# Expert weights in column sections on one queue, mask work behind the norm's powers, and a reordered head of an eight-core transformer kernel

## The edit

W1 comes in four sections of 256 columns, all experts together, laid out by the host so that each of the eight transfers is contiguous in a partition (4 KB); SyncE issues all of them, sections 0 and 1 right after the first tile's band is read back, 2 and 3 between the second tile's transfers. The first late pack and the first bias row move from GpSimd's queue to SyncE's, ahead of the experts. The mask is loaded last, and GpSimd converts it after the two powers of the FFN's norm. The split bias b1 is written earlier. In the head: the identity is loaded apart from the other constants and the query pack before them; VectorE clears half of one tile ahead of the statistics and the other half later; the tails of the first band come from a product of their own in the bank of the keys; keys are multiplied ahead of the clip products; one of ScalarE's bias additions moves behind the band copies. Two hunks with declarations of semaphores are left out.

```diff
@@ -53,8 +53,8 @@
 WIDE = (BIT_EPS / 127.0) ** 2
-PARTS_LOADED = (2, 4, 6, 8)
-EXPERTS_BY_POOL = PARTS_LOADED[0]
+SECTIONS, PIECES = 4, 2
+SECTION = E * C * I // SECTIONS
 WAIT_FOR_QUERIES = 1
@@ -144,7 +144,7 @@
 POOL_ORDER = steps("""
-    ffn_stats 0, gelu 0, ffn_stats 1, ffn_out 0, l1_stats 0, l1_in 0, gelu 2, ffn_out 1, l1_stats 1, l1_in 1, scores 26, x3_stats 0, x3_stats 1
+    ffn_stats 0, gelu 0, ffn_stats 1, mask 0, ffn_out 0, l1_stats 0, l1_in 0, gelu 2, ffn_out 1, l1_stats 1, l1_in 1, scores 26, x3_stats 0, x3_stats 1
 """)
@@ -185,7 +185,7 @@
         w1_mem, wf_mem = sb("w1_mem", [P, E * C * I]), sb("wf_mem", [P, IC * D])
-        w1, wf = w1_mem[:, :].rearrange("p (e c i) -> p e c i", e=E, c=C), wf_mem[:, :].rearrange("p (i d) -> p i d", i=IC)
+        w1, wf = w1_mem[:, :].rearrange("p (n e c i) -> p n e c i", n=SECTIONS, e=E, c=C), wf_mem[:, :].rearrange("p (i d) -> p i d", i=IC)
         setup_at, pack_at = {}, {}
@@ -386,19 +386,15 @@
-        def load_expert(engine, e, half):
-            at = slice(half * I // 2, (half + 1) * I // 2)
-            signal = w1_started if half == 0 and e < EXPERTS_BY_POOL else w1_loaded[half]
-            engine.dma_start(w1[:, e, :, at], w1_in[e][:, at].rearrange("(c p) i -> p c i", p=P)).then_inc(signal, 16)
-
-
         @block.sync
...
             sp.dma_start(X[:, 0, :], tile(x, 0)).then_inc(x_loaded[0], 16)
-            sp.dma_start(const_mem[:, :], consts).then_inc(const_loaded, 16)
-            for n in ("q", "c", "k"):
+            sp.dma_start(ident, consts[:, 0:P]).then_inc(ident_loaded, 16)
+            load_pack("q")
+            sp.dma_start(const_mem[:, P:], consts[:, P:]).then_inc(const_loaded, 16)
+            for n in ("c", "k"):
                 load_pack(n)
@@ -425,8 +421,12 @@
             load_pack("v")
+            sp.wait_ge(b1_zeroed, 1)
+            for i in range(PARTS):
+                sp.wait_ge(b1_split, 2 * i + 1)
+                sp.dma_start(b1_parts[ROWS * i:ROWS * i + E, :], b1_cut[:, i, :]).then_inc(b1_ready, 16)
             sp.wait_ge(zeros_made, 3)
-            sp.wait_ge(rel1_zeroed, 1)
+            sp.wait_ge(rel1_zeroed, 2)
             sp.wait_ge(scr_zeroed[1], 16)
@@ -446,36 +446,38 @@
-            def load_experts(slot):
-                for section in range(PARTS_LOADED[slot], PARTS_LOADED[slot + 1]):
-                    load_expert(sp, section % E, section // E)
+            def load_experts(section, piece):
+                at, n = section * SECTION, SECTION // PIECES
+                sp.dma_start(w1_mem[:, at + piece * n:at + (piece + 1) * n], w1_in[section][:, piece * n:(piece + 1) * n]).then_inc(w1_loaded[section], 16)
             write_probs(0)
+            read_band(0)
             write_probs(1)
-            read_band(0)
             read_band(1)
+            sp.dma_start(late_mem[:, 0:LATE_FIRST], late[:, 0:LATE_FIRST]).then_inc(late_loaded[0], 16)
+            sp.dma_start(rows[:, 0, :], rows_in[0:D].partition_broadcast(P)).then_inc(rows_loaded[0], 16)
+            for section in range(2):
+                for piece in range(PIECES):
+                    load_experts(section, piece)
+            write_probs(2)
+            load_experts(2, 0)
+            read_band(2)
+            load_experts(2, 1)
+            write_probs(3)
             for half in range(2):
...
             sp.wait_ge(pool_consts, 2)
-            load_experts(0)
-            for m in range(T):
-                sp.dma_start(mask_u8[:, m, :], tile(mask, m)).then_inc(mask_loaded, 16)
-            sp.wait_ge(b1_zeroed, 1)
-            for i in range(PARTS):
-                sp.wait_ge(b1_split, 2 * i + 1)
-                sp.dma_start(b1_parts[ROWS * i:ROWS * i + E, :], b1_cut[:, i, :]).then_inc(b1_ready, 16)
-            write_probs(2)
-            load_experts(1)
-            read_band(2)
-            write_probs(3)
+            load_experts(3, 0)
             read_band(3)
-            load_experts(2)
+            load_experts(3, 1)
             sp.dma_start(rows[:, 1:, :].rearrange("p r d -> p (r d)"), rows_in[D:].partition_broadcast(P)).then_inc(rows_loaded[1], 16)
...
             sp.dma_start(late_mem[:, LATE_FIRST:], late[:, LATE_FIRST:]).then_inc(late_loaded[1], 16)
+            for m in range(T):
+                sp.dma_start(mask_u8[:, m, :], tile(mask, m)).then_inc(mask_loaded, 16)
             for u in range(T):
@@ -497,12 +499,11 @@
             Gp.memset(rel0[:, 0, :, :], 0.0).then_inc(zeros_made, 1)
-            pool.wait_ge(const_loaded, 16)
-            Gp.tensor_copy(step_mem[:, :].rearrange("p (m i) -> p m i", i=R), step_blocks.unsqueeze(2).broadcast_to([P, BLOCKS + 1, R])).then_inc(steps_spread, 1)
             pool.wait_ge(ones_made, 3)
...
                 deviation(u)
-            pool.wait_ge(xn_ready, T)
+            pool.wait_ge(const_loaded, 16)
+            Gp.tensor_copy(step_mem[:, :].rearrange("p (m i) -> p m i", i=R), step_blocks.unsqueeze(2).broadcast_to([P, BLOCKS + 1, R])).then_inc(steps_spread, 1)
             Gp.memset(rel0[:, 1, :, :], 0.0).then_inc(zeros_made, 1)
@@ -530,22 +531,10 @@
                     pool.wait_ge(b1_split, 2 * i + 2)
-            for written in w_written[:C]:
-                pool.wait_ge(written, 16 * RG)
-            pool.dma_start(late_mem[:, 0:LATE_FIRST], late[:, 0:LATE_FIRST]).then_inc(late_loaded[0], 16)
-            pool.dma_start(rows[:, 0, :], rows_in[0:D].partition_broadcast(P)).then_inc(rows_loaded[0], 16)
-            for e in range(EXPERTS_BY_POOL):
-                load_expert(pool, e, 0)
             pool.wait_ge(rows_loaded[0], 16)
...
             Gp.tensor_tensor(XB[:, :, :], X[:, :, :], rows[:, BO0:BO0 + 1, :].broadcast_to([P, T, D]), ALU.add).then_inc(xb_ready, 1)
-            pool.wait_ge(mask_loaded, 16 * T)
-            Gp.tensor_scalar(mask_add[:, :, :], mask_u8[:, :, :], MASKED, None, ALU.mult).then_inc(pool_order, 1)
-            pool.wait_ge(pool_order, 1)
-            for u in range(T):
-                Gp.affine_select(out=mask_add[:, u, :], in_=mask_add[:, u, :], compare_op=ALU.is_ge, fill=MASKED,
-                                 base=TILE[u] * P, pattern=[[-1, S]], channel_multiplier=1).then_inc(mask_ready, 1)
@@ -566,6 +555,13 @@
                     add_row(FB, FN, BF_, t).then_inc(fb_ready, 1)
+                elif step == "mask":
+                    pool.wait_ge(mask_loaded, 16 * T)
+                    Gp.tensor_scalar(mask_add[:, :, :], mask_u8[:, :, :], MASKED, None, ALU.mult).then_inc(pool_order, 1)
+                    pool.wait_ge(pool_order, 1)
+                    for u in range(T):
+                        Gp.affine_select(out=mask_add[:, u, :], in_=mask_add[:, u, :], compare_op=ALU.is_ge, fill=MASKED,
+                                         base=TILE[u] * P, pattern=[[-1, S]], channel_multiplier=1).then_inc(mask_ready, 1)
                 elif step == "l1_in":
@@ -600,15 +596,13 @@
                 A.activation(q_plain[:, 0, of_tile(u)], bank(Q_BANK[u][0])[:, 0:P], ACT.Identity, bias=setup("bq")[:, 0:1]).then_inc(q_sbuf, 1)
-                if u == 0:
-                    add_bias_to_steps(range(1))
...
             copy_band(0)
-            add_bias_to_steps(range(1, G))
+            add_bias_to_steps(range(G))
             act.wait_ge(scr_zeroed[0], 16)
@@ -722,7 +716,7 @@
             V.memset(v1[:, :, :, :], 0.0).then_inc(v1_zeroed, 1)
-            V.memset(rel1[:, 1, :, :], 0.0).then_inc(rel1_zeroed, 1)
+            V.memset(rel1[:, 1, 0:KPAD // 2, :], 0.0).then_inc(rel1_zeroed, 1)
             for u in range(T):
@@ -739,8 +733,12 @@
                 for o in range(C):
-                    dve.wait_ge(band_copied, C * u + o + 1)
-                    last = bank(BAND_BANK[u][o])[:, 0:D].rearrange("p (r h) -> p r h", h=H8)[:, BAND:BAND + 1, :]
+                    if u == 0:
+                        dve.wait_ge(tail_psum, o + 1)
+                        last = bank(K0_BANK[o])[:, 0:H8].unsqueeze(1)
+                    else:
+                        dve.wait_ge(band_copied, C * u + o + 1)
+                        last = bank(BAND_BANK[u][o])[:, 0:D].rearrange("p (r h) -> p r h", h=H8)[:, BAND:BAND + 1, :]
                     V.tensor_tensor(band[:, u, o, BAND:JB, :], last.broadcast_to([P, JB - BAND, H8]),
@@ -754,15 +752,16 @@
                 V.tensor_tensor(k0[:, own, :], chunks(bank(K0_BANK[half])), k0_add[:, own, :], ALU.add).then_inc(k0_ready[half], 1)
+            after(V.tensor_tensor(mx_cut, setup("clip_last"), setup("clip_first"), ALU.subtract))
             keep_queries(0)
-            after(V.tensor_tensor(mx_cut, setup("clip_last"), setup("clip_first"), ALU.subtract))
-            V.tensor_tensor(mx_clip.rearrange("p (h d) -> p h d", h=H8), mx_cut.unsqueeze(1).broadcast_to([P, H8, ROWS]),
-                            of_head.unsqueeze(2).broadcast_to([P, H8, ROWS]), ALU.mult).then_inc(mx_ready, 1)
             dve.wait_ge(const_loaded, 16)
...
             keep_queries(1)
```

(35 more changed lines are left out.)

## What the kernel has to compute

```python
x = x + xattn0(layernorm(x), ctx)        # softmax(q k^T + q rel_k[clip(j - i, -16, 16)]), then w v + w rel_v
x = x + ffn0(layernorm(x))               # 4 experts, argmax router: gelu(x W1[e] + b1[e]) Wo + bo + x, layer_norm(1e-12) * gamma + beta
x = x + xattn1(layernorm(x), ctx, mask)  # causal and masked softmax(q k^T / 4) v Wout + b
x = x + bit_ffn(x)        # ternary weight, 8-bit activations, scale back
```

## Baseline

| | before |
|---|---|
| median of 3 runs | 133.89 us (132.79 to 146.86) |
| the profiled execution's own time, and its span | 133.69 us, 131.9 us (slowest of 128.7 to 131.9) |
| TensorE busy (matmul) | 118.5 us, 90% |
| VectorE, ScalarE, GpSimd busy | 76.4, 67.6, 33.9 us |
| DMA | 14.31 MB, mean 109 GB/s |
| mean granted TensorE clock by core | 0.957 to 0.970 |

### Profiler output for the unedited kernel

One profiled execution on the slowest core, in us unless ns is written; L12 is line 12 of the kernel. 1 busy time (PEld: TensorE's weight loads), 2 busy tenths in 40 slices (PEclk: granted clock), 3 DMA queues, 4 the chain that ended last, 5 costly groups with the idle time before them and its releaser, 6 DMA issues. The chain is left out here.

```text
span 131.9 us, 2908 instructions; the slowest of 8 cores (128.7 to 131.9 us)
## 1 busy us (share of the span) xinstructions
PE 118.5 (90%) x1012; PEld 100.7 (76%) x1012; DVE 76.4 (58%) x314; ACT 67.6 (51%) x199; POOL 33.9 (26%) x57
## 2 busy tenths in 40 slices
PE   7889999999999823999999999999999988998851
PEld 7878777777889611979999998999898866776430
DVE  5856597999988422261014215722831676879973
ACT  4055177899989602302000440013198587999850
POOL 8789930002600343000041000270000023024320
PEclk9999999999999995559999999999999999999998
DMA  4894797706799869269894000000000000000002
GB/s 117 160 334 157 177 217 182 203 23 140 155 250 145 303 149 332 89 138 302 167 323 167 0 5 2 0 2 0 5 0 0 0 0 5 0 5 5 0 0 80
DMA packets 8954, 14.31 MB, mean 109 GB/s; under 512 B 1804, under 2 KB 5132, under 8 KB 8940
## 3 DMA queue, kind: packets, MB, share of 16 engines
q1 hardware_dynamic: 8188, 12.23, 34.2%
q0 software_dynamic: 416, 1.45, 4.8%
q10 hardware_dynamic: 336, 0.45, 1.1%
HBM read 11.24 MB, written 2.87 MB: 107 GB/s over the span
## 5 line engine op out<-in xcount | busy, mean ns | idle before, releaser
L643 ACT ACTIVATE rel<-sm,mx 128x256 f32<-128x256 f32 (+1 forms) x48 | 24.4, 553 | 5.2 <-DVE mx L793 5.1
L793 DVE CUSTOM_DVE_ANT_0 sm<-PS,rel 128x256 f32<-128x256 f32 x32 | 17.9, 617 | 0.7 <-issue 0.7
L945 PE MATMUL PS<-w,w_mem 128*128 128x128 f32 x128 | 16.1, 282 | 0.0
L945 PE MATMUL PS<-rel,w_mem 128*128 128x128 f32 x128 | 15.6, 278 | 0.0
L945 PEld LDWEIGHTS PS<-w,w_mem 128*128 128x128 f32 x128 | 15.3, 196 | 0.2
L1076 PE MATMUL PS<-const_mem,rel 128*128 128x128 f32 x80 | 13.3, 296 | 2.4 <-issue 1.3
L492 POOL TENSOR_TENSOR rs<-rs,minus_half 128x1 f32<-128x1 f32 x10 | 5.9, 586 | 36.7 <-DVE rs L718 36.5
L945 PEld LDWEIGHTS PS<-rel,w_mem 128*128 128x128 f32 x128 | 14.9, 192 | 0.1
L586 ACT ACTIVATE wt<-PS 128x512 f32<-128x512 f32 (+1 forms) x21 | 11.5, 564 | 6.1 <-PE PS L1076 5.9
L1076 PEld LDWEIGHTS PS<-const_mem,rel 128*128 128x128 f32 x80 | 10.1, 166 | 4.4 <-issue 2.7
L793 DVE CUSTOM_DVE_ANT_0 sm<-PS,mask_add 128x256 f32<-128x256 f32 (+1 forms) x32 | 9.6, 353 | 5.5 <-issue 5.5
(11 more groups left out here) (177 smaller groups left out, 222.5 us busy)
## 6 DMA issues: line engine op xcount, KB each, us to landing
w_mem<-in_w SPq DMA_DIRECT2D x6, 512.0 KB, 6.3
w_mem<-in_w POOLq DMA_DIRECT2D x2, 512.0 KB, 12.4
wf_mem<-in_wf SPq DMA_DIRECT2D x1, 1024.0 KB, 13.8
band<-w_scr SPq DMA_DIRECT2D x4, 192.0 KB, 3.6
late_mem<-in_late SPq DMA_DIRECT2D x1, 768.0 KB, 14.5
rel<-e_scr SPq DMA_DIRECT2D x4, 158.0 KB, 3.8
w_scr<-w SPq DMA_DIRECT2D x8, 79.0 KB, 2.0
w_scr<-rel SPq DMA_DIRECT2D x8, 79.0 KB, 3.7
```

The lines of the kernel that those rows point to most:

```text
L643: ins = A.activation(dst, sm[:, n % S_RING, i, 0:nk], ACT.Exp, bias=mx[:, a, h:h + 1], scale=-1.0, accum_out=sums[:, a, h:h + 1])
L793: ins = V.tensor_tensor_reduce(out=sm[:, n % S_RING, i, 0:nk], in0=bank(n % S_RING)[:, i * S:i * S + nk], in1=added, scale=1.0, scalar=3.0 ...
L945: ins = TE.matmul(dst, lhsT, rhs, start=i == 0, stop=i == len(pairs) - 1, **kw)
```

## On the chip

The edit cost 3.1% of the run time.

| | before | after |
|---|---|---|
| median | 133.38 us (132.79 to 133.89, and one of 146.86; 4 runs) | 137.57 us (136.24 to 137.76, 4 runs) |
| ratio to the kernel before | | 1.031, 95% interval 1.023 to 1.039 |
| profiled execution, its spans by core | 133.69 us, 128.7 to 131.9 | 137.76 us, 131.8 to 136.0 |
| TensorE's work; GpSimd's | 118.5 us; 33.9 us | 118.7 us; 31.2 us |

A forecast was written before the change was run, and what follows sets the result against it. The prediction took TensorE to bound everything after FN's transposes, busy nearly all the time up to 110 us. Its terms, 4.8 + 1.8 + 0.7 - 1.0 = 6.3 us, led from 133.9 to about 127.6 us, range 125.0 to 131.0.

The forecast's parts named there:

- FN's transposes come at 46.4 us instead of 51.2, since the bias row and the power no longer wait: TensorE's idle gap between 46 and 52 us: earlier bias row and power bring FN's transposes forward, worth 4.8 us.
- Everything later is bound by TensorE, so what this chain gains is kept: After FN's transposes: TensorE is busy nearly all the time up to 110 us, so the 4.8 us gained ahead stays.
- The hops (the band's writes and reads) start earlier but share the queue, so I book a stall of 1 us: Second tile's band through DRAM: started earlier, wanted by TensorE at about 54 us; a loss of 1 us is booked.
- share the queue: Second tile's band transfers: they stand in one queue with the expert sections, part of the reason for booking 1 us.
- the strongest way to the other side: Two megabytes of experts ahead of second tile's writes hold band beyond 60 us; TensorE stalls some 6, time 134 us.
- Without the gap the clock should hold: 1.8 us gained: Matrix work of 7.6 us after the gap, run at clock 0.55: full clock without the gap, estimated at 1.8 us.
- The head gains 0.7 us: Start of the kernel: the first shifted band leaves for DRAM some 0.7 us earlier, so VectorE's first softmax sum waits less.

## Afterwards

### Why the prediction was wrong

The prediction was 127.6 us, faster; the measured time is 137.57, 3.1% slower. **The main cause: the change brings TensorE 5.6 us earlier to the second tile's band, a set of probabilities that is written to DRAM and read back, but the band does not come earlier. The expert weights in flight ahead of and between its transfers hold it until 59.0 us by the median of the cores (56.8 before; 53.0 with no section of them ahead of its first write). So TensorE waits 4.9 to 8.0 us, and its clock falls to half in or right behind that wait, which costs 2.2 us more.**

- *"FN's transposes come at 46.4 us instead of 51.2, since the bias row and the power no longer wait": right.* They started at 46.2 to 46.5 us on seven cores and at 47.9 on the eighth. The wait of 2.6 to 4.3 us ahead of them is gone. The gain is 3.7 us by the medians of the cores; the 4.8 forecast were taken from the slowest core.
- *"Everything later is bound by TensorE, so what this chain gains is kept": wrong, the first failed step.* Before the change the band was back at 56.0 to 58.8 us at the latest and TensorE took it up 0.5 to 2.8 us later: two paths nearly level. With only the mask's conversion moved behind the powers in the kernel before, FN's transposes came as early, the band still came at 56.9 us by the median, TensorE waited 1.9 to 6.5 us for it, and the median went from 132.8 to 135.0 us.
- *"The hops (the band's writes and reads) start earlier but share the queue, so I book a stall of 1 us": the direction right, the term mis-sized.* It is 4.9 to 8.0 us. One microsecond would have needed the band back at about 55 us. The first writes did start 4.8 us earlier by the medians (36.4 against 41.2) but took 12.0 instead of 6.5 us to land, and so landed 0.7 us later. The kernel before had 2 MB of expert weights in flight at that time too; it only wrote later, since three small transfers ahead held SyncE for 2.9 to 8.9 us. Starting the writes sooner behind the same bytes gained nothing here. With 1 MB ahead of them they took 7.2 us (time ratio to the kernel before 1.011), with none 3.9 us (ratio 1.0015, no different from the kernel before). The prediction named this as the strongest way to the other side, falling clock included, at 134 us; it came out 3.6 us above that. Which part of the new order makes the band 2.2 us later than in the kernel before was not isolated: 0.7 us are there when the first writes have landed, the rest comes behind them, where half sections now stand between the second tile's transfers.
- *"share the queue": the wrong resource.* With the same 2 MB issued by GpSimd, in another queue, the writes still took 10.5 us and the time ratio was 1.023. Of the 8.1 us between 12.0 with the 2 MB and 3.9 with none, the queue's order is worth 1.5; the rest are the bytes in flight. The Trainium skill, DMA: Bandwidth & Descriptors, section Issuing engines are not separate DMA queues, says that transfers issued by different engines run on the same 16 DMA engines and interleave; by the 10.5 against 12.0 us, this case agrees.
- *"Without the gap the clock should hold: 1.8 us gained": right ahead of the band, wrong for the whole.* From FN's transposes to the point where TensorE is ready for the band it took 8.5 to 9.4 us before and 6.9 after, 1.95 us less by the medians, but these were spent in the wait. There was a gap, only later, and the clock fell to 0.50 in it or right behind it. Before, the slow stretch lay ahead of the band's return and cost at most the 0.5 to 2.8 us by which TensorE came after the band; now it lies behind it. With 26 products of ones run in the wait the clock stayed at 1.00, the distance from band to down products returned from 19.8 to 17.7 us, and the ratio to the kernel before was 1.024 instead of 1.031, a difference within the intervals. The Trainium skill, TensorE: Matmul & The Clock Gate, Part 1, says that the array is throttled by default and activity releases it; the windows of one core, 0.50 in the idle stretch from 56 to 60 us and 1.00 with the products in it, agree.
- *"The head gains 0.7 us": not there.* VectorE's first sum starts at 15.8 us by the median, against 15.95. The first tile's band did leave 0.7 us earlier by the medians (9.8 against 10.5 us), as forecast, but the read behind it was issued at 12.1 to 13.4 us, before at 12.4 to 13.3. It was no part of the loss by the median; on the slowest core alone of the one profile it was 2 us (17.97 against 15.94), which no run isolated.

What the sum comes to, by the medians of the cores: TensorE's gain of 5.6 us ahead of the band (3.7 of the gap, 1.95 of the clock) is lost in waiting for it, 0.6 us more is lost since the band is later than TensorE used to take it, and 2.2 us for the clock behind it; the spans grew by 2.75 us. The slowest core's grew by 4.1 us, of which 2.1 stand ahead of the band's transposes and 1.85 behind them. Clearing the transfers out of the band's way showed what stands next: with no section ahead of the first hop, TensorE waited 0.8 to 3.0 us for the second tile's FN, whose power stands in GpSimd's program behind rows that the moved weights now delay, and up to 1.9 us for W1. Two cores of the run with only 1 MB of the weights ahead, which waited 0 and 0.5 us for the band, spanned 124.8 and 125.0 us against a median of 130.3 before, so most of the gain that was forecast exists on a core whose band is back at 53 us and which nothing new holds up behind it; no kernel here got all eight cores there, and why the cores differ by 5 us in one execution stays open.

### What to carry to other kernels

A wait taken away is worth the distance to the next arrival on the same engine: read when each later input lands, not only whether the engine waited for it, since an input that lands just in time shows no wait. Ahead of a round trip through DRAM count the bytes in flight in every queue; here the first megabyte ahead of some small writes added 3.3 us to their landing and the second, with half a section more behind them, 4.8. Started 4.8 us sooner behind 2 MB, the same writes landed 0.7 us later than before. When idle time moves, ask on which side of the next fixed arrival the slow clock behind it falls.

### What the runs showed of the hardware

- Four writes of 79 KB landed 3.9, 7.2 and 12.0 us after the first was issued (medians of eight cores), with 0, 1 and 2 MB of W1 just ahead of them (in the last case 0.5 MB more right behind), and 10.5 us with the 2 MB in GpSimd's queue. In the kernel before, with its 2 MB started between 31.7 and 35.1 us, the writes began at 36.8 to 43.6 us and had landed at 46.8 to 49.0 us: 10.0 us for the earliest, 4.8 to 5.5 for the two latest.
- Behind that traffic SyncE was held 2.9 to 8.9 us by the issue of three transfers of 8 KB; a read of the band took it 0.34 us.
- Idle time and clock did not go together simply: after waits of 1.7 to 2.4 us behind the kernel's own products the clock stayed at 1.00 on three cores (1 MB ahead), and after 3.3 us of products of ones and waits of 1.9 to 2.1 us it fell to 0.81 to 0.86 in the windows behind it on two others. In the kernel before with only the mask moved, it stayed at 1.00 on two cores after waits of 1.9 and 2.0 us. What decides it was not tried.
- In one execution of the program with 1 MB ahead the band's return differed between cores by 5.4 us (52.7 to 58.1 us), and the spans by 8.3 us (124.8 to 133.1).
